# Causal attention of a four-layer network: first two batches' scores alternating between two sets of PSUM banks, last two batches' transposed scores rotating through six banks, one group ahead

**Profiler page.** How to read it: one execution, slowest core, us unless ns; L and a number is a source line. 1 busy time by engine, 2 the same in 40 slices (tenths; PEclk the granted TensorE clock), 3 DMA queues, 4 the chain that set the end, 5 groups by cost and what they waited for, 6 DMA issues and landing times. The chain is left out here.

```text
span 1278.7 us, 28290 instructions
## 1 busy us (share of the span) xinstructions
PE 1086.9 (85%) x9308; PEld 651.6 (51%) x9309; DVE 807.8 (63%) x1536; ACT 621.7 (49%) x1106; POOL 382.6 (30%) x508
## 2 busy tenths in 40 slices
PE   5487777998659999979789999999985799998596
PEld 2254677884425555536535555554452355555342
DVE  8743234535558888737776666667664688886355
ACT  4622333443426666643265565556541465666364
POOL 2244576661324444444040000000000244444102
PEclk9699998998859999989889999999986799999798
DMA  9589635624622332242000000000054233321002
GB/s 294 190 271 301 196 93 143 166 65 154 216 58 83 93 91 85 73 133 72 1 1 1 0 0 0 0 0 0 0 171 140 78 88 95 91 83 51 1 1 66
DMA packets 166127, 116.47 MB, mean 91 GB/s; under 512 B 15764, under 2 KB 158878, under 8 KB 166066
## 3 DMA queue, kind: packets, MB, share of 16 engines
q1 hardware_dynamic: 161458, 106.76, 27.8%
q0 software_dynamic: 4608, 8.93, 2.0%
HBM read 72.85 MB, written 39.65 MB: 88 GB/s over the span
## 5 line engine op out<-in xcount | busy, mean ns | idle before, releaser
L1652 DVE TENSOR_REDUCE at_mx<-banks 128x12 f32<-128x1536 f32 x128 | 225.2, 1759 | 82.5 <-PE banks L1520 79.8
L1636 ACT ACTIVATE at_p<-banks 128x512 f32<-128x512 f32 x384 | 213.9, 593 | 79.8 <-PE banks L1529 79.3
L1484 POOL TENSOR_SCALAR_AFFINE_SELECT at_p<-at_p 128x512 f32<-128x512 f32 x256 | 162.1, 634 | 252.8 <-ACT at_p L1636 249.3
L1529 PE MATMUL banks<-at_qbl,at_kst 128*128 128x512 f16 x384 | 129.9, 391 | 16.8 <-ACT at_p L1636 15.1
L1475 POOL COPY at_va<-v_all 128x256 f32 (+1 forms) x32 | 12.7, 396 | 312.2 <-PEq L1503 312.2
L1916 PE MATMUL banks<-f_h_hi,w_hi_h 128*128 128x512 f16 x256 | 97.0, 379 | 0.0
L1917 PE MATMUL banks<-f_h_lo,w_hi_h 128*128 128x512 f16 x256 | 97.0, 379 | 0.0
L1918 PE MATMUL banks<-f_h_hi,w_lo_h 128*128 128x512 f16 x256 | 97.0, 379 | 0.0
L493 POOL DMA_INDIRECT expert_outs<-ex_x_lo,rows_back_to x80 | 80.0, 1001 | 44.4 <-issue 29.2
L1539 PE MATMUL banks<-at_p,at_va 128*32 128x256 f32 x1024 | 85.4, 394 | 7.1 <-POOL at_p L1484 2.2
L482 POOL DMA_INDIRECT expert_rows<-xn_tok,slot x64 | 64.3, 1004 | 85.4 <-DVE slot L1045 43.3
(11 more groups left out here) (408 smaller groups left out, 2343.9 us busy)
## 6 DMA issues: line engine op xcount, KB each, us to landing
xnT<-kernel_padded SPq DMA_DIRECT2D x8, 1024.0 KB, 8.2
at_qst<-at_q_stacked SPq DMA_DIRECT2D x32, 256.0 KB, 3.0
at_ksc<-at_k_stacked SPq DMA_DIRECT2D x32, 256.0 KB, 3.3
at_kst<-at_k_stacked SPq DMA_DIRECT2D x32, 256.0 KB, 2.8
at_qbl<-at_q_stacked SPq DMA_DIRECT2D x128, 64.0 KB, 1.9
expert_rows<-ex_h_sb SPq DMA_DIRECT2D x1, 5760.0 KB, 17.0
gate_up_then_rows<-expert_rows SPq DMA_DIRECT2D x20, 260.0 KB, 3.3
ssm_powers<-kernel_padded SPq DMA_DIRECT2D x4, 1024.0 KB, 6.8
```

The lines of the kernel that those rows point to most:

```text
L1484: pool.affine_select(out=blk, in_=blk, compare_op=ALU.is_ge, fill=0.0, base=0, pattern=[[0, 4], [1, P]], channel_multiplier=-1).then_inc(p ...
L1529: pe.matmul(o, kst[m][:, g, kt * P:kt * P + P], qbl[m][:, g, :, qt * P:qt * P + P], start=True, stop=True).then_inc(t_mm, 1)
L1636: act.activation(dst, k.ps[:, T_B[(g * 3 + n) % 2], :].rearrange("p (j q) -> p j q", j=4), ACT.Exp, scale=scale).then_inc(p_ready, 1)
L1652: dve.tensor_reduce(mx[:, :, g * 4:g * 4 + 4].rearrange("p n j -> p j n"), k.ps[:, 0:4, 0:3 * P].rearrange("p j (n t) -> p j n t", t=P), A ...
```

**Starting point.**

| what | value |
|---|---|
| median of 3 runs | 1285.07 us |
| lowest and highest of them | 1280.97 and 1286.88 us |
| the profiled execution's own time | 1280.51 us |
| its span, first to last instruction | 1278.7 us |
| mean granted TensorE clock in it | 0.926 of full speed |
| attention of layer 1 | from about 343 to 570 us |
| attention of layer 3 | from about 971 to 1198 us |

**Computes.**

```python
def attention(xn, Wq, Wk, Wv, Wo, bo):      # layer 3 has no bo
    q, k, v = heads(xn @ Wq), heads(xn @ Wk), heads(xn @ Wv)
    s = q @ k.T / sqrt(8)                   # per batch and head, 256 x 256
    s = where(key <= query, s, -inf)
    return (softmax(s) @ v) @ Wo + bo
```

**Change tried.** Four edits, all in `attend`:

1. For the first two batches (`opening`) the scores of groups 1 and 3 go to banks 4 to 7, those of groups 0 and 2 to banks 0 to 3. PE's wait is for the maxima of the group before the last, not of the last one. The maxima read the same set. Group 1 of the second batch also waits for `m_copied`, since its set contains bank 7, in which the first batch's maxima are transposed.
2. In the steps in which an opening batch is `mid`, `turn_max` stands before the `scores_T` blocks of the `old` batch, not behind the first two.
3. For the last two batches (`closing`) the transposed scores rotate through banks 4, 5, 0, 1, 2, 3. PE issues all three blocks of group g+1 in group g, before `done`'s part and `values`; the wait is for the exponential six blocks back. The first use of banks 0 to 3 waits for all maxima.
4. ACT takes the exponential of a single element into a new tile `spare` before its first step.

```diff
+        spare = k.sb(f"{tag}_spare", [1, 1], ctx=st)
+        def opening(batch):
+            return isinstance(batch[0], int) and batch[0] == 0
+
+        def closing(batch):
+            return batch is not None and isinstance(batch[0], int) and batch[0] == BATCH // 2 - 1
+
+        def turn_bank(batch, n):
+            return (4, 5, 0, 1, 2, 3)[n % 6] if closing(batch) else T_B[n % 2]
+
+        def score_banks(batch, g):
+            first = 4 if opening(batch) and g % 2 else 0
+            return slice(first, first + 4)
...
             def scores(batch, g):
-                m = batch[1]
-                pe.wait_ge(s_free, b_of(batch) * NG + g + 1)
+                m, banks = batch[1], score_banks(batch, g)
+                if opening(batch) or (batch[0] == 1 if isinstance(batch[0], int) else False) and batch[1] == 0 and g == 0:
+                    if b_of(batch) * NG + g:
+                        pe.wait_ge(s_free, b_of(batch) * NG + g)
+                else:
+                    pe.wait_ge(s_free, b_of(batch) * NG + g + 1)
+                if opening(batch) and batch[1] and g == 1:
+                    pe.wait_ge(m_copied, 1)
...
             def scores_T(batch, g, block):
-                pe.wait_ge(p_ready, b_of(batch) * 12 + n + 1)
-                o = k.ps[:, T_B[n % 2], :]
+                if not closing(batch) or (m == 0 and n < 2):
+                    pe.wait_ge(p_ready, b_of(batch) * 12 + n + 1)
+                elif m == 0 and n < 6:
+                    pe.wait_ge(s_free, 1 + BATCH * NG)
+                else:
+                    pe.wait_ge(p_ready, b_of(batch) * 12 + n - 3)
+                o = k.ps[:, turn_bank(batch, n), :]
...
             def step(new, mid, old, done):
+                ahead = closing(old)
...
                     if new is not None:
                         scores(new, g)
-                    if old is not None:
+                    if mid is not None and g == 0 and opening(mid):
+                        turn_max(mid, True)
+                    if old is not None and (not ahead or g == 0):
                         scores_T(old, g, 0)
                         scores_T(old, g, 1)
-                    if mid is not None and g == 0:
-                        turn_max(mid, mid in ((0, 0), (0, 1), (1, 0)) if isinstance(mid[0], int) else False)
+                        if ahead:
+                            scores_T(old, g, 2)
+                    if mid is not None and g == 0 and not opening(mid):
+                        turn_max(mid, mid == (1, 0) if isinstance(mid[0], int) else False)
+                    if ahead and g + 1 < NG:
+                        for block in range(3):
+                            scores_T(old, g + 1, block)
...
                         if g:
                             values(old, g - 1)
-                        scores_T(old, g, 2)
+                        if not ahead:
+                            scores_T(old, g, 2)
...
             act.sem_inc(back_copied, 1)
+            act.activation(spare[:], k.eps[0:1, 0:1], ACT.Exp)
```

More of the change, by code:

```diff
@@ L1515, in scores @@
                         rows = slice(32 * j, 32 * j + 32)
-                        pe.matmul(k.ps[:, j, at:at + keys], qst[m][rows, g, at:at + P], ksc[m][rows, g, 0:keys],
+                        pe.matmul(k.ps[:, banks.start + j, at:at + keys], qst[m][rows, g, at:at + P], ksc[m][rows, g, 0:keys],
                                   start=(at == 0), stop=False, skip_group_check=True)
                 for j in range(4):
-                    o = k.ps[:, j, 0:3 * P].rearrange("p (n t) -> p n t", t=P)[:, 0:3:2, :]
+                    o = k.ps[:, banks.start + j, 0:3 * P].rearrange("p (n t) -> p n t", t=P)[:, 0:3:2, :]
                     ins = pe.matmul(o, k.ident16[:], k.mask_qk[:, 0:2, :], start=False, stop=True, skip_group_check=True)
@@ L1635, in step @@
                             dst = p0[:, g, :, qt * P:qt * P + P] if kt == 0 else p1[:, g, :, :]
-                            act.activation(dst, k.ps[:, T_B[(g * 3 + n) % 2], :].rearrange("p (j q) -> p j q", j=4),
+                            act.activation(dst, k.ps[:, turn_bank(old, g * 3 + n), :].rearrange("p (j q) -> p j q", j=4),
                                            ACT.Exp, scale=scale).then_inc(p_ready, 1)
@@ L1652, in maxima @@
                 dve.tensor_reduce(mx[:, :, g * 4:g * 4 + 4].rearrange("p n j -> p j n"),
-                                  k.ps[:, 0:4, 0:3 * P].rearrange("p j (n t) -> p j n t", t=P),
+                                  k.ps[:, score_banks(batch, g), 0:3 * P].rearrange("p j (n t) -> p j n t", t=P),
                                   AX.X, ALU.max, negate=True).then_inc(s_free, 1)
```

**Effect.** Faster: a run takes 2.8% less time than it did.

The changed kernel takes **1248.26 us** (median of 4 runs, 1246.85 to 1248.76), the kernel before 1283.73 us in the same comparison. The ratio is 0.9721, 95% interval 0.9695 to 0.9747: 2.8% faster, 35.5 us by the medians. The forecast was 1252 us with a range from 1244 to 1262, a gain of 32.8 us. The profiled execution took 1246.85 us with a span of 1245.1, 33.6 less than before.

What follows compares the result with a forecast made beforehand. PE and DVE take turns in the opening, a chain through PE, ACT and POOL bounds the closing, and PE bounds the loop. 2 x 12.0 + 2 x 4.4 = 32.8 us off 1285.07 gives 1252 us, range 1244 to 1262.

Steps and rivals of the forecast that it cites:

- Edit 1: Opening: with two sets of banks, maxima start every 1.81 us; the `m_copied` wait costs 1.1 us once per attention.
- The loads are late next: Before step 2: the `ksc` load lands at 361.2 and sets its start; step 2 begins 8.85 us earlier.
- Rival B: Opening: `qst` and `ksc` take twice 3.6 us, each attention gives back 3.6; gain 25.6, 1259 us; chance 0.09.
- Edits 2 and 4: Step 2's first scores to first exponential: 2.8 us instead of 4.47; first exponential 10.5 us earlier per attention.
- The clock: Opening and early step 2: earlier rise from 1.2 GHz saves 1.5 us per attention, bounds 0 to 3.
- Edit 3: Closing, steps 16 and 17: blocks issued a group ahead save 4.4 us per attention, bounds 0 to 7.1.
- Rival C: Layer 1's closing gain is hidden by SP's weight loads: 4.4 us less, 1257 us; chance 0.05.
- D: Closings: the clock falls, eight groups each at 4.26 instead of 2.74 us; gain 9, 1276 us; chance 0.04.
- E: Loop: low clock carried in from the opening, 6.1 us per step, cancels the 32.8 after 5.4 steps; chance 0.03.
- The sum: Whole kernel: 2 x 12.0 opening plus 2 x 4.4 closing, 32.8 us saved, 1252 us; chance 0.78.

Runs made afterwards that it cites:

- third buffer: Changed kernel with q and k of batch (1,0) in tiles of their own, loaded when the attention starts: 1245.41 us, ratio 0.9696.
- opening alone: Kernel before the change with edits 1 and 2 only, closing and table load as before: 1264.67 us against 1283.4, ratio 0.9856.
- changed, without the table load in advance: Changed kernel without edit 4, the one-element exponential: 1252.42 us.
- changed, again: Changed kernel once more, unedited, beside two other runs on one chip: 1250.26 us, ratio 0.9741.
- changed, six banks in the old order: Changed kernel with six banks in the closing, but block 2 of a group behind the values again: 1259.09 us.
- changed, three banks: Changed kernel with the closing's blocks a group ahead but rotating through three banks (4, 5, 0): 1252.88 us.
- changed, loads first: Changed kernel with q and k of batch (1,0) loaded in step 1, ahead of SP's wait for the first batch's maxima: 1249.44 us.
- fillers: Changed kernel with five more 512-column matmuls on PE per attention's opening, ahead of its wait for batch (1,0)'s loads: 1248.71 us against 1250.26.
- the old order in layer 1: Changed kernel with the transpose of the maxima back behind the first two transposed blocks in the opening: 1254.41 us.
- the closing alone: Kernel before the change with edit 3 only: 1273.86 us, ratio 0.993.
- the last run: Changed kernel with q and k tiles for batch (1,0), plus 18 more 512-column matmuls before each attention: 1244.48 us, ratio 0.9714.

**Why the prediction was right, point by point.**

**Edit 1, right, a little too careful.** The turn-taking of PE and DVE is gone. I had 1.81 us between maxima from adding a gap of 0.06 to each; back to back they are 1.67 apart, less than the 1.76 of a single one. The copy of `mT` ended 1.05 us after `neg`, not 1.4. The cost of the `m_copied` wait was put at 1.1 us; DVE stood 0.93.

**The loads are late next, right.** `ksc` was to set the start of step 2, 18.0 us after the first scores; it did, at 16.85, with PE standing 2.48 us. The third buffer shows it: with the load taken off the path, the opening falls by another 1.5 / 1.2 us. Rival B (the loads take longer) had the right place and a wrong step: not the loads of `qst` and `ksc` were slower, but in some executions the store ahead of them, by about 2 us, mostly in layer 1.

**Edits 2 and 4, right in the direct part.** 2.8 us from step 2's first scores to the first exponential; 2.36 measured (359.58 to 361.94). The opening up to the first exponential was forecast to save 10.5 us and saved 12.1 and 12.5. This is the term that was mis-sized, by the maxima (0.4 us), the faster copy (0.35), the shorter way to the exponential (0.4) and the scores' first group at the full clock (0.5), which was luck. The table load is worth more than the 1.28 I gave it: 1.6 and 1.9 us per attention when it is the only edit, and 2.6 in the changed kernel's layer 3, where the stores compare.

**The clock, right in size and wrong in its reason.** The middle of 1.5 us per attention stood for a rise somewhere in the opening or early in step 2. Behind the first exponential 1.3 and 1.2 us came; that a middle between 0 and 3 lay so close is luck. The clock did not rise in the first batch, where PE was busy 5.78 of 6.80 us at 1.2 GHz; it rose about 21 us after the first scores. The Trainium skill (TensorE: Matmul & The Clock Gate, on what is actually happening) says that activity releases the low clock. By that rule, as I had weighed it, the rise would have come in the first batch and the term would have been 3.0; it did not hold for this opening, and the measurement decides.

What the low clock costs can be read from all profiles together, since nothing in the loop differs between them:

| kernel | clock rises after the first scores, layer 1 / 3 | after the first exponential | loop |
|---|---|---|---|
| before | 37.2 / 37.1 | 5.8 / 5.8 | 166.6 / 166.7 |
| opening alone | 24.3 / 27.1 | 3.7 / 6.7 | 166.2 / 167.1 |
| changed, without the table load in advance | 27.7 / 27.3 | 5.8 / 6.8 | 166.7 / 167.2 |
| changed | 21.2 / 20.9 | 2.0 / 2.0 | 165.3 / 165.5 |
| changed, again | 24.0 / 21.0 | 2.7 / 2.3 | 165.6 / 165.5 |
| changed, six banks in the old order | 22.2 / 20.0 | 1.3 / 0.9 | 165.0 / 165.0 |
| changed, three banks | 23.7 / 23.5 | 4.1 / 4.1 | 167.1 / 166.0 |
| changed, loads first | 22.3 / 23.2 | 3.8 / 5.4 | 166.3 / 166.6 |
| changed, third buffer | 20.1 / 20.4 | 2.4 / 2.7 | 165.5 / 165.8 |

Each microsecond of low clock behind the first exponential makes the loop 0.36 us longer, by a straight line through 25 of the 28 attentions that leaves none of them more than 0.35 off; the other three are the 167.1 of the run with three banks, which is 1.0 above the line, and the two with fillers. A slow group gives the same price: 4.26 us at the low clock for 2.74 at the full one, so 1.52 lost in 4.26. The change took the low clock behind the first exponential from 5.8 to 2.0 us, which by that price is 1.4 us, where 1.3 and 1.2 were measured.

When the clock rises is less clear. The four kernels with the same opening (changed, again, six banks in the old order, three banks) have it 20.0 to 24.0 us after the first scores, so 1 or 2 us between two runs says nothing. Clearly outside that, among the kernels with the new opening, are those without the table load in advance (24.3 to 27.7), the old order in layer 1 (27.7, with a late store), and the fillers (17.0 and 16.9). I had read from this that PE's pauses decide. The run with the loads first speaks against it: in layer 3 PE had no pause before step 2 and the rise still came at 23.2. What decides stays open.

**Edit 3, right, mis-sized by 0.5.** Forecast 4.4, measured 4.9 and 4.9 in the closing. Nine exponentials took 4.51 us (0.50 each), where I had 0.56 from shorter rows; the wait for the `cT` copy was 1.24 and 1.78 us where I had 0.9 and 1.15. The tail lost 0.3 to the clock. That the chain held the closing, so that more banks alone change nothing, is shown by the run with six banks and the old order. That more than three banks are needed as well is shown by the run with three, and I had not seen it.

**Rival C, the weight loads.** It did not decide: the closing alone saved 5.0 us in layer 1 and 5.2 in layer 3. But the slack of 5.6 us that I meant to leave 1.2 of is down to 0.5.

**Rivals D and E.** The clock stays at 1.00 through the closing with six banks, as D's counter-argument had it; the rule of the Trainium skill on cycling through PSUM banks (TensorE: Matmul & The Clock Gate, on a second failure mode) is not borne out here, where PE is busy 15.60 of the closing's 16.40 us. E did not happen: from 364 us on the clock is full until 548, in the tail.

**The sum, close in part by luck.** Opening and loop together saved 13.4 and 13.7 us per attention where I had 12.0 (the second lies above my upper bound of 13.5), the closing and the tail 4.5 and 4.6 where I had 4.4: 36.2 us in the attentions against 32.8. The unchanged rest of the kernel happened to take 2.6 us more in the profiled execution. The forecast of 1252 also started from a median of 1285.07, which came out at 1283.73 with one more run.

**What to carry to other kernels.**

Where two engines take turns on one buffer, a second set of banks removes the shorter of the two from the sum; work out at once which transfer was hidden behind that sum, since it is the next to wait for. Where an in-order engine issues the first link of a chain behind its last link, more buffers change nothing until the order is changed, and once it is, too few buffers make it wait with everything queued behind: price both. At the start of a stage, look at how long the low clock reaches into the work that PE bounds: here each microsecond of it cost 0.36 us, and a table load ahead of the first exponential cost up to twice its length.

**What the hardware showed that was not expected.**

- Maxima back to back start 1.67 us apart although one alone takes 1.76 (four in 6.75 us, three in 5.09).
- PE at 1.2 GHz and busy 85% of the time (5.78 of 6.80 us) did not get the full clock; with the loads first it was busy 19.9 of 23.1 us in layer 3 before the clock was up. Brought in at the full clock (the last run) it lost it in the first batch, with PE busy 1.88 of 3.40 us; the same work takes PE less time at that clock.
- The first store of 8 KB from `mT` to DRAM in each attention lands so that the first q load is issued 1.4 us after it (21 times) or 3.0 to 3.7 us after it (7 times), with nothing in between; later stores of the opening have values in between too (2.3 us for the third one of the changed kernel's layer 3). What delays it stays open: DMA traffic beside it is small in both cases (12 and 7 GB/s), and no run was made for it.
